# A conditioned rotation and a transformer block on one core: no copy of Z in the head, late z products behind the first qkv products, another order in the last stage

## The chip, the core and the metric

The kernel runs on one core of a Trainium2 chip. A core has engines that run side by side: TensorE (PE in the profile; its weight loads are PEld), VectorE (DVE), ScalarE (ACT), GpSimd (POOL) and SyncE (SP), which here only issues transfers. Each engine takes its own instructions in order, and the engines meet through semaphores. Matrix products read SBUF and leave their results in PSUM. The metric is the device time of one execution in microseconds (us), as the median of several executions.

## The reference

Two samples (B = 2) of T = 1024 tokens of width H = 288, and a condition vector for each.

```python
def L0(x, cond, P, W, b):                   # P: 288 x 64, D = 64
    U, _ = qr(P)
    v = silu(cond) @ W.T + b                # 2016 angles per sample
    R = expm(A(v))                          # A: skew-symmetric 64 x 64
    z = einsum('btn,nd->btd', x, U)
    return x + einsum('btd,nd->btn', z @ R - z, U)

def L1(x, c, ...):                          # 16 heads of 18
    sh, sc, g, sh2, sc2, g2 = split(silu(c) @ w_mod + b_mod, 6)
    q, k, v = split((ln(x) * (1 + sc) + sh) @ w_qkv + b_qkv)
    q, k = ln(q, g_q), ln(k, g_k)           # per head
    o = softmax(q @ k.T * 18 ** -0.5) @ v
    x = x + g * (o @ w_proj + b_proj)
    xn2 = ln(x) * (1 + sc2) + sh2
    h = gelu(xn2 @ w1 + b1)                 # width 1152
    return x + g2 * (h @ w2 + b2)
```

## The kernel before, in words

The kernel is written as five engine programs, each a list in a fixed order with its semaphore waits. Nothing is scheduled by a program: the order in the text is the order on the engine. It has a head and three stages.

**Head, 0 to about 101 us.** U is not formed by a QR routine. Z is the 64x64 matrix PᵀP, and it is eliminated column by column in PSUM (64 turns), while two more matrices, M and N, follow four turns behind it. In a turn `z_step(k)` on VectorE (L1463) takes the reciprocal of the pivot, writes row k of Z, halved, to `z_row` (L1473) and the column to `z_col` (L1475), and TensorE applies them in `update_z(k)` (L971 to 974). `m_step` and `update_mn` (L982 to 990) do the same for M and N. After every eighth column (k = 7, 15, ..., 63) `read_diagonal` (L1456) sums the diagonal of Z into `diag` (L1459) and copies the whole of Z out of PSUM into `z_rows` (L1461). GpSimd's `rows_of_r` (L521) waits for both, raises the diagonal to the power -0.5 (L527) and scales the rows with it into `R_half`, which M's pivots need. Between the updates TensorE runs other products after the table `EXTRAS`: z of batch 0 (`head_z0`, L1006 to 1016, products of 64x128), the rotation angles (`angles`, L993 to 1001), the matrix exponential and the modulation.

**First products, 101 to about 123 us.** z of batch 1, 24 products of `head_z0`, runs here, between the rotations of the first tiles (`rotate`), their turns into columns (`turn`, L1151 to 1158) and the second half of the modulation. ScalarE copies z out of PSUM (`keep_z0`), fills the slots that `rotate` reads (`fill_z`, L830), modulates the turned rows and casts them to fp16 (`modulate`, `cast`, L862). The qkv products are made of fp16 halves: high by high, high by low, low by high. `low_part` (L631) on GpSimd subtracts the high half from the fp32 values, once for the two full chunks and once for the remainder of 32 rows. TensorE's `step_a(0)` waits for that (`low_ready`) before the first qkv product (L1166).

**The rest of stage A, to about 184 us,** repeats this for 16 tiles of 128 tokens. **Stage B** is the attention: 8 groups of 4 heads, 32 units each; ScalarE's exponentials of 128x1024 set its pace and TensorE's products lie beside them.

**Last stage, about 421 us to the end.** Eight chunks of 256 tokens (two tiles, `j` = 0 and 1). In a chunk TensorE runs the up products of nine pieces of the hidden width (`c_up`, L1396 to 1404, seven products each), for which ScalarE computes the gelu in two steps (L945, L948) and VectorE subtracts the high half (`split_hid`, L1885); then come the down products of tile 0 and of tile 1 (`c_down`, L1414), 27 each, three a piece. Between them stand steps of the next chunk: `c_turn_o` behind up pieces 0 and 2, `c_project` behind pieces 5 and 7, `c_turn_x` (L1390, its turn at L1267) of tile 0 behind seven pieces of `c_down` of tile 0 and of tile 1 behind nine. On VectorE `c_residual` (L1887; the gate at L1854, the sum at L1859, the statistics at L1861 and L1866) stands behind the split of pieces 5 and 7, and behind the ninth come `c_normalise` of both tiles (L1868, writing `xn_c` at L1799 and L1800), `c_result` of tile 0 (L1892: it reads the down sum at L1894 and adds at L1899), `split_x` of both tiles (L1873: two casts, the subtraction of the remainder at L1880 and of the full chunks at L1881) and `c_result` of tile 1. ScalarE modulates the turned rows (L936) between. GpSimd prepares the residual with its bias (`c_inputs`, L718), and makes the low part of the turned attention output (`c_low`, L705).

Who waits for whom at a chunk's end: the turn of x needs the normalised rows, the modulation needs the turn, `split_x` needs the modulation, and the next chunk's first up product needs `split_x` of both tiles.

## Time and profile before

| | |
|---|---|
| median of 3 executions | 556.69 us (556.27 to 557.34) |
| the profiled execution, a fourth | 555.49 us |
| its span in the trace | 553.8 us |
| busy, PE | 531.6 us, 96% of the span |
| busy, PEld (beside PE) | 289.2 us, 52% |
| busy, DVE | 318.1 us, 57% |
| busy, ACT | 385.6 us, 70% |
| busy, POOL | 169.3 us, 31% |
| the chain that ended last | PE 36%, ACT 31%, issue 16%, DVE 13%, POOL 2% |

The span is what the hardware profiler recorded of one execution; all rows below come from that one. A row of the timeline gives the start from the span's beginning and the duration. An fp32 product shows as two records ("x2"), an fp16 product as one. Records on TensorE overlap, since its products are pipelined: the pitch from one start to the next, not the duration of one, is what a product costs in an unbroken queue.

### The profile page before, as it was taken

What the parts mean: (1) busy time and instruction counts of PE and PEld (TensorE: products, weight loads), DVE (VectorE), ACT (ScalarE), POOL (GpSimd) and SP (SyncE); (2) the same over time, 40 slices, a digit from 0 to 9 for tenths busy, and PEclk for the clock granted to TensorE, in tenths of its full rate; (3) what the DMA queues carried; (4) which work ended last, traced back from release to release, by engine and by line L of the source; (5) the groups of instructions that cost most, each with busy time, mean ns of one, the idle gap of its engine ahead of it and who ended that gap; (6) DMA issues with size and microseconds to landing.
All of it is one profiled execution on the core that took longest, in us unless ns stands there. A gap on an engine that the chain in (4) does not pass through costs nothing.

```text
span 553.8 us, 11980 instructions
## 1 busy us (share of the span) xinstructions
PE 531.6 (96%) x4372; PEld 289.2 (52%) x4372; DVE 318.1 (57%) x1101; ACT 385.6 (70%) x661; POOL 169.3 (31%) x344
## 2 busy tenths in 40 slices
PE   4999999999998999999999999999999999999997
PEld 3666886666665222222222322222227887888886
DVE  3788887448898613131323225334366778877783
ACT  1002210368876999999999999999996655666553
POOL 5626351247875500000000000002016444555420
PEclk9999999999999999999999999999999999999999
DMA  7949000830000000030000000030000000000000
GB/s 174 219 107 281 15 6 3 32 44 2 2 2 0 2 1 2 1 99 21 1 1 1 1 2 1 2 97 0 2 1 3 24 22 22 13 12 22 22 22 22
DMA packets 10662, 18.09 MB, mean 33 GB/s; under 512 B 2154, under 2 KB 8747, under 8 KB 10316
## 3 DMA queue, kind: packets, MB, share of 16 engines
q1 hardware_dynamic: 10604, 17.32, 14.1%
q8 instruction: 36, 0.59, 0.4%
q14 instruction: 22, 0.18, 0.1%
HBM read 14.29 MB, written 2.36 MB: 30 GB/s over the span
## 4 chain that ended last, share of the span: by engine, by line
PE 36%; ACT 31%; issue 16%; DVE 13%; POOL 2%; DMA 0%; ACTq 0%; SPq 0%; POOLq 0%; DVEq 0%
ACT arena L905 24%; PE ps L988 4%; PE ps L1403 3%; PE ps L974 3%; PE ps L1253 3%; PE ps L1414 3%; PE ps L1166 2%; ACT arena L945 2%; PE ps L1239 2%; PE ps L1016 2%; PE ps L990 2%; ACT arena L948 2%; PE ps L1095 1%; DVE arena L1880 1%; PE ps L1001 1%
## 5 line engine op out<-in xcount | busy, mean ns | idle before, releaser
L905 ACT ACTIVATE arena<-ps 128x1024 f32<-128x1024 f32 x256 | 235.0, 1292 | 0.8 <-PE ps L1239 0.7
L1253 PE MATMUL ps<-arena,v_op 128*32 128x512 f32 x1024 | 136.2, 604 | 0.4 <-ACT arena L905 0.4
L1239 PE MATMUL ps<-arena 64*128 64x512 f16 x512 | 84.7, 384 | 6.0 <-DVE qkn L1596 0.7
L1239 PEld LDWEIGHTS ps<-arena 64*128 64x128 f16 x512 | 20.4, 93 | 94.1 <-ACT arena L905 86.7
L1403 PE MATMUL ps<-arena 128*128 128x256 f16 x432 | 57.2, 272 | 0.5
L1663 DVE COPY o_acc<-ps 128x512 f32<-128x512 f32 x16 | 11.1, 691 | 79.4 <-PE ps L1253 79.4
L1414 PE MATMUL ps<-arena 128*128 128x288 f16 x288 | 56.5, 286 | 0.0
L659 POOL COPY v_op<-v_all 128x576 f32 (+1 forms) x8 | 5.4, 671 | 166.4 <-PE ps L1253 166.4
L945 ACT ACTIVATE arena<-ps,b_sb 128x256 f32<-128x256 f32 x72 | 33.4, 464 | 29.7 <-PE ps L1404 29.7
L1885 DVE TENSOR_TENSOR arena<-arena 128x256 f16<-128x256 f32 x72 | 38.1, 549 | 21.9 <-ACT arena L948 21.1
L1403 PEld LDWEIGHTS ps<-arena 128*128 128x128 f16 x432 | 41.4, 97 | 8.8 <-DVE arena L1881 2.7
L1166 PE MATMUL ps<-arena 128*128 128x288 f16 x192 | 42.6, 289 | 0.7 <-POOL arena L637 0.7
L1414 PE MATMUL ps<-v_all,arena 128*128 128x288 f16 x144 | 41.2, 286 | 0.0
L1253 PEld LDWEIGHTS ps<-arena,v_op 128*32 128x32 f32 x1024 | 20.3, 108 | 39.9 <-issue 38.3
L1620 DVE COPY arena<-ps 128x1024 f16<-128x1024 f16 x16 | 11.0, 689 | 38.0 <-PE ps L1173 38.0
L974 PE MATMUL ps<-z_row,arena 64*64 64x64 f32 x126 | 28.0, 324 | 4.4 <-DVE arena L1475 4.1
L1414 PEld LDWEIGHTS ps<-arena 128*128 128x128 f16 x288 | 28.2, 98 | 6.7
L948 ACT ACTIVATE arena<-arena 128x256 f16<-128x256 f32 x72 | 30.0, 417 | 2.3
L1166 PE MATMUL ps<-wqkv_low,arena 128*128 128x288 f16 x96 | 27.5, 287 | 0.0
L988 PEld LDWEIGHTS ps<-arena 64*64 64x64 f32 x126 | 18.3, 204 | 17.1 <-DVE arena L1495 13.2
L1173 PEld LDWEIGHTS ps<-ident,arena 128*128 128x128 f16 x256 | 14.4, 98 | 24.2 <-issue 23.3
L936 ACT ACTIVATE arena<-ps,mod_cols 128x128 f32<-128x128 f32 (+1 forms) x42 | 15.5, 450 | 16.2 <-PE ps L1268 16.2
(243 smaller groups left out, 967.7 us busy)
## 6 DMA issues: line engine op xcount, KB each, us to landing
arena<-in_W_fold SPq DMA_DIRECT2D x1, 2304.0 KB, 17.9
x_sb<-in_x SPq DMA_DIRECT2D x2, 1152.0 KB, 10.7
out<-arena SPq DMA_DIRECT2D x16, 144.0 KB, 1.8
arena<-in_w_mod SPq DMA_DIRECT2D x1, 1944.0 KB, 27.0
qkn<-in_w SPq DMA_DIRECT2D x1, 1296.0 KB, 6.5
qkn<-in_x_t SPq DMA_DIRECT2D x1, 1152.0 KB, 7.9
v_all<-in_x_t SPq DMA_DIRECT2D x1, 1152.0 KB, 7.8
qkn<-in_w SPq DMA_DIRECT2D x1, 1152.0 KB, 5.8
```

The source lines that it names most:

```text
L905: act.activation(prob[:, u % 8, :], ps[:, slot:slot + 2, :].rearrange("p a q -> p (a q)"), ACT.Exp, scale=HD ** -0.5).then_inc(exp_done, 1)
L936: ins = act.activation(xn2T[0:rows, c, P128 * j:P128 * j + P128], ps[0:rows, banks[2], P128 * c:P128 * c + P128], ACT.Identity, scale=mod_ ...
L945: act.activation(hid[:, m, :], ps[:, 3 + m % 3, 0:CH], ACT.Gelu_apprx_tanh, scale=1.0 / W_SCALE, bias=b1_sb[:, m:m + 1]).then_inc(h_ready, 1)
L948: act.activation(hid_h[:, m, :], hid[:, m, :], ACT.Copy).then_inc(hh_ready, 1)
L974: pe.matmul(Z[0:D, k + 1:k + 1 + D], z_col, z_row[:, k + 1:k + 1 + D], start=False, stop=False, skip_group_check=True).then_inc(z_ready, 1)
L988: pe.matmul(M[0:D, k + 1:D], cols, rows[:, k + 1:D], start=False, stop=False, skip_group_check=True).then_inc(m_ready, 1)
L1166: pe.matmul(to, xs[:, j, c, :], w[:, c, cols], start=(c == i == 0), stop=False)
L1239: mm = pe.matmul(ps[:, 2 * (n % SLOTS) + e, :], qk_op[rows, 1 - g % 2, 1, h, P128 * kt:P128 * kt + P128], qk_op[rows, 1 - g % 2, 0, h, 512 ...
L1253: mm = pe.matmul(ps[32 * h:32 * h + 32, PV, :], v_op[:, g % 2, kt, h, :], prob[:, (2 * w + h // 2) % 8, 512 * (h % 2):512 * (h % 2) + 512] ...
L1403: pe.matmul(to, w[:, c, cols], xs[:, c, :], start=(c == i == 0), stop=False)
L1414: mm = pe.matmul(ps[:, 6 + j, 0:H], h[:, m, tokens], w[:, m, :], start=(m == i == 0), stop=(m == FF - 1 and i == 2))
L1885: dve.tensor_tensor(hid_l[:, m, :], hid[:, m, :], hid_h[:, m, :], ALU.subtract).then_inc(hl_ready, 1)
```

## The change

**In the head** `read_diagonal` no longer copies Z. `z_row` gets two halves of its own, one for each block of eight columns in turn, GpSimd zeroes them once at the start, and `rows_of_r` scales the halved rows that `z_step` has written into the half of its block. It waits for the sum of the diagonal before the power and for the rows (`zrow_ready`) before the scaling.

**At the first products** z of batch 1 is split in two: ten of its 24 products stay where they were, 14 stand behind the first two thirds of tile 0's qkv products. ScalarE fills the z slots before the modulation is kept, and keeps the rest of z in its step for tile 0. VectorE makes the low part of tile 0 itself (`first_low`), the small subtraction ahead of the large one, and normalises tile 0 ahead of the modulation's columns. `low_part` waits for one step fewer between its two subtractions.

**In the last stage** the projections stand behind up pieces 4 and 6, the residuals behind the splits of pieces 3 and 5, the turn of tile 0 behind six pieces of down products. `c_normalise` of tile 0 stands behind the split of piece 6, that of tile 1 and `split_x` of tile 0 behind that of piece 8, ahead of `c_result` of tile 0.

```diff
@@ -281,10 +281,9 @@
 bf = sb("bf", [32, D])
-z_row = sb("z_row", [D, P128])
+z_row = sb("z_row", [D, 2, P128])
 z_col = head_sb(D, D)
 z_rcp = sb("z_rcp", [D, 1])
-z_rows = head_sb(D, D)
 diag = sb("diag", [D, 1])
@@ -516,6 +515,7 @@
 pool.memset(neg_half[:, :], -0.5).then_inc(eye_ready, 1)
+pool.memset(z_row[:, :, :], 0.0).then_inc(eye_ready, 1)
 n_rs = 0
@@ -523,11 +523,12 @@
 buf = (n_rs - 1) % 2
-pool.wait_ge(diag_ready, 2 * n_rs)
+pool.wait_ge(diag_ready, n_rs)
 pool.tensor_tensor(diag_rs[:, :], diag[:, :], neg_half[0:D, 0:1], ALU.pow).then_inc(diagrs_ready, 1)
...
 pool.tensor_tensor(diag_r[:, buf:buf + 1], diag[:, :], diag_rs[:, :], ALU.mult).then_inc(r_ready, 1)
-pool.tensor_scalar(R_half[:, buf, :], z_rows[:, :], diag_rs[:, 0:1], 0.5, ALU.mult, ALU.mult).then_inc(r_ready, 1)
+pool.wait_ge(zrow_ready, min(BLK * n_rs, D - 1))
+pool.tensor_scalar(R_half[:, buf, :], z_row[:, buf, 0:D], diag_rs[:, 0:1], None, ALU.mult).then_inc(r_ready, 1)

@@ -633,7 +634,7 @@
 pool.tensor_tensor(xT_l[:, j, :, :], xT[:, j, 0:2, :], xT_h[:, j, 0:2, :], ALU.subtract).then_inc(low_step, 1)
-pool.wait_ge(low_step, n + 1)
+pool.wait_ge(low_step, n)
 pool.tensor_tensor(xT_h[low, j, 2, :], xT[low, j, 2, :], xT_h[low, j, 2, :], ALU.subtract).then_inc(low_ready, 1)
@@ -664,8 +665,8 @@
     layer_rstd(n, n % 2)
-    if n > 0:
-        low_part(n - 1, n - 1)
+    if n == 2:
+        low_part(1, 1)
 tiles_of(step_a)
@@ -830,10 +831,10 @@

-keep_mod(1)
 act.wait_ge(z0_ready, NT // 4)
...
     fill_z(n, n)
+keep_mod(1)
 act.wait_ge(k_psum, 1)
@@ -866,13 +867,10 @@
 act.wait_ge(modcol_ready, 8)
-for q in range(NT // 4, NT // 4 + 2):
-    keep_z0(q)
+keep_z0(NT // 4)
 for n in range(2):
...
     cast(n, n)
-    keep_z0(NT // 4 + 2 + n)
-act.wait_ge(z0_ready, NT // 2)

@@ -882,6 +880,10 @@
 act.activation(qk_sq, ps[:, Q_BANK[j]:Q_BANK[j] + 2, 0:H], ACT.Square).then_inc(sq_ready, 1)
+if n == 0:
+    for q in range(NT // 4 + 1, NT // 2):
+        keep_z0(q)
+    act.wait_ge(z0_ready, NT // 2)
 if batch[2] is not None:
@@ -961,7 +963,7 @@
     pe.matmul(Z[0:D, 0:D], P_sb[:, c, :], P_sb[:, c, :], start=(c == 0), stop=(c == NC - 1))
-pe.wait_ge(eye_ready, 1)
+pe.wait_ge(eye_ready, 2)
 eye = eye2[0:D, :]
@@ -971,7 +973,7 @@
 pe.wait_ge(zcol_ready, k + 1)
-pe.matmul(Z[0:D, k + 1:k + 1 + D], z_col, z_row[:, k + 1:k + 1 + D], start=False, stop=False,
+pe.matmul(Z[0:D, k + 1:k + 1 + D], z_col, z_row[:, k // BLK % 2, k + 1:k + 1 + D], start=False, stop=False,
           skip_group_check=True).then_inc(z_ready, 1)
@@ -1186,16 +1188,12 @@
 pe.wait_ge(k_ready, 5)
-for n in range(z0_late + 2, z0_late + 2 * NC):
+for n in range(z0_late + 2, z0_late + 5):
     head_z0(n)
...
     rotate(n, n % 2, 0)
-for n in range(z0_late + 2 * NC, z0_late + 3 * NC):
-    head_z0(n)
 turn(1)
-for n in range(z0_late + 3 * NC, NT // 2 * NC):
-    head_z0(n)
 pe.wait_ge(modcol_ready, 12)
@@ -1207,6 +1205,9 @@
 qkv(n, j, 1)
+if n == 0:
+    for i in range(z0_late + 5, NT // 2 * NC):
+        head_z0(i)
 if j == 1:
@@ -1428,14 +1429,14 @@
             c_turn_o(n0 + 3, 1)
-        if m == 5:
+        if m == 4:
             c_project(n0 + 2, 0)
-        if m == 7:
+        if m == 6:
             c_project(n0 + 3, 1)
-c_down(c_no, 0, range(7))
+c_down(c_no, 0, range(6))
 if b_next is not None:
     c_turn_x(n0 + 2, 0)
-c_down(c_no, 0, range(7, FF))
+c_down(c_no, 0, range(6, FF))
 if b_next is not None:
@@ -1458,7 +1459,6 @@
                          op0=ALU.mult, op1=ALU.add, accum_out=diag[:, :]).then_inc(diag_ready, 1)
-dve.tensor_copy(z_rows[:, :], Z[0:D, 0:D]).then_inc(diag_ready, 1)

@@ -1470,7 +1470,7 @@
 dve.reciprocal(z_rcp[:, :], Z[0:D, k:k + 1]).then_inc(zrcp_ready, 1)
-dve.tensor_scalar(z_row[:, k + 1:k + 1 + D], Z[0:D, k + 1:k + 1 + D], 0.5, None, ALU.mult).then_inc(zrow_ready, 1)
+dve.tensor_scalar(z_row[:, k // BLK % 2, k + 1:k + 1 + D], Z[0:D, k + 1:k + 1 + D], 0.5, None, ALU.mult).then_inc(zrow_ready, 1)
 dve.wait_ge(zrcp_ready, k + 1)
@@ -1623,13 +1623,21 @@

+def first_low():
+
+    low = slice(2 * REM, 3 * REM)
+    dve.wait_ge(cast_ready, 1)
+    dve.tensor_tensor(xT_h[low, 0, 2, :], xT[low, 0, 2, :], xT_h[low, 0, 2, :], ALU.subtract)
+    dve.tensor_tensor(xT_l[:, 0, :, :], xT[:, 0, 0:2, :], xT_h[:, 0, 0:2, :], ALU.subtract).then_inc(low_ready, 1)
+
 rotated(0, 0)
...
 first_mean(1, 1)
+normalise(0, 0)
 modulation_columns(1)
-normalise(0, 0)
 normalise(1, 1)
+first_low()
 rotated(2, 0)
@@ -1901,17 +1909,19 @@
     split_hid(c_no, m)
-    if b_next is not None and m == 5:
-        c_residual(n0 + 2, 0, b_next, c_no + 1)
-    if b_next is not None and m == 7:
-        c_residual(n0 + 3, 1, b_next, c_no + 1)
-if b_next is not None:
-    for j in range(2):
-        c_normalise(n0 + 2 + j, j)
+    if b_next is not None:
+        if m == 3:
+            c_residual(n0 + 2, 0, b_next, c_no + 1)
+        if m == 5:
+            c_residual(n0 + 3, 1, b_next, c_no + 1)
+        if m == 6:
+            c_normalise(n0 + 2, 0)
+        if m == 8:
+            c_normalise(n0 + 3, 1)
+            split_x(n0 + 2, 0)
 c_result(n0, 0, b, c_no)
 if b_next is not None:
-    for j in range(2):
-        split_x(n0 + 2 + j, j)
+    split_x(n0 + 3, 1)
 c_result(n0 + 1, 1, b, c_no)
```

TensorE at the first products, before. L1016 is `head_z0`, L1156 and L1158 are the turn of x, L1148 is `rotate`, L1166 is a qkv product:

```order
L1016 MATMUL ps<-v_all,arena 64x128 x8
L1156 MATMUL ps<-ident,xn_c 128x128 x2
L1158 MATMUL ps<-ident,xn_c 32x128 x3
L1148 MATMUL ps<-arena 128x288 x2
L1016 MATMUL ps<-v_all,arena 64x128 x6
L1156 MATMUL ps<-ident,xn_c 128x128 x2
L1158 MATMUL ps<-ident,xn_c 32x128 x3
L1016 MATMUL ps<-v_all,arena 64x128 x6
L1166 MATMUL ps<-arena 128x288
L1166 MATMUL ps<-wqkv_low,arena 128x288
```

The same place after the change (L1018 is `head_z0`, L1158 and L1160 the turn, L1150 `rotate`, L1168 and L1169 the qkv products):

```order
L1018 MATMUL ps<-v_all,arena 64x128 x6
L1158 MATMUL ps<-ident,xn_c 128x128 x2
L1160 MATMUL ps<-ident,xn_c 32x128 x3
L1150 MATMUL ps<-arena 128x288 x2
L1158 MATMUL ps<-ident,xn_c 128x128 x2
L1160 MATMUL ps<-ident,xn_c 32x128 x3
L1168 MATMUL ps<-arena 128x288
```

The three groups of z products around the two turns, eight, six and six, have become one of six ahead of the first turn, and the qkv products follow the second turn directly.

Behind the first two thirds of tile 0's qkv products, after the change, stand the others of them, ahead of the turn of tile 2:

```order
L1168 MATMUL ps<-wqkv_low,arena 128x288
L1168 MATMUL ps<-arena 128x288
L1169 MATMUL ps<-arena 128x288
L1018 MATMUL ps<-v_all,arena 64x128 x14
L1158 MATMUL ps<-ident,xn_c 128x128 x2
L1160 MATMUL ps<-ident,xn_c 32x128 x3
L1168 MATMUL ps<-arena 128x288
```

Fourteen z products stand here that stood ahead of the first qkv product.

VectorE in the middle of a chunk of the last stage, before. L1885 is the split of a hidden piece, L1854 to L1866 the residual of tile 1, L1799 and L1800 the normalised rows, L1894 and L1899 the result, L1877 to L1881 the split of x:

```order
L1885 TENSOR_TENSOR arena<-arena 128x256 x2
L1854 SCALAR_TENSOR_TENSOR x_cur<-ps,gate 128x288
L1859 TENSOR_TENSOR x_cur<-x_cur,x_sb 128x288
L1861 BN_STATS stats<-x_cur 128x6
L1866 BN_AGGR mean_var<-stats 128x2
L1885 TENSOR_TENSOR arena<-arena 128x256
L1799 TENSOR_SCALAR xn_c<-x_cur,mean_var,rstd 128x288
L1800 TENSOR_SCALAR xn_c<-x_cur,mean_var,rstd 128x64
L1799 TENSOR_SCALAR xn_c<-x_cur,mean_var,rstd 128x288
L1800 TENSOR_SCALAR xn_c<-x_cur,mean_var,rstd 128x64
L1894 SCALAR_TENSOR_TENSOR arena<-ps,gate 128x288
L1899 TENSOR_TENSOR arena<-arena 128x288
```

The same work after the change (L1893 the split of a hidden piece, L1862 to L1874 the residual of tile 1, L1807 and L1808 the normalised rows, L1885 to L1889 the split of x, L1902 the result):

```order
L1862 SCALAR_TENSOR_TENSOR x_cur<-ps,gate 128x288
L1867 TENSOR_TENSOR x_cur<-x_cur,x_sb 128x288
L1869 BN_STATS stats<-x_cur 128x6
L1874 BN_AGGR mean_var<-stats 128x2
L1893 TENSOR_TENSOR arena<-arena 128x256
L1807 TENSOR_SCALAR xn_c<-x_cur,mean_var,rstd 128x288
L1808 TENSOR_SCALAR xn_c<-x_cur,mean_var,rstd 128x64
L1893 TENSOR_TENSOR arena<-arena 128x256 x2
L1807 TENSOR_SCALAR xn_c<-x_cur,mean_var,rstd 128x288
L1808 TENSOR_SCALAR xn_c<-x_cur,mean_var,rstd 128x64
L1885 CAST arena<-arena 96x128
L1886 CAST arena<-arena 128x2x128
```

The residual of tile 1 has moved ahead of two more splits of hidden pieces, the normalised rows of tile 0 ahead of two, and a split of x now stands between the normalised rows of tile 1 and the result of tile 0.

## Rows read from the trace of the kernel before

**Rows 1.** View of line L1461: operation, durations in ns (least, median, most), starts.

```profile
L1461 DVE COPY arena<-ps x8: 209/210/214, 12.6 to 89.5; 64x64 f32<-64x64 f32 x8
```

**Rows 2.** Timeline, VectorE, head: start us, us, engine, line, operation, out<-in, shapes.

```profile
23.99 0.21 DVE L1461 COPY arena<-ps 64x64 f32<-64x64 f32 x1
24.13 0.15 DVE L1472 RECIPROCAL z_rcp<-ps 64x1 f32<-64x1 f32 x1
```

**Rows 3.** Chain that ended last, in order of time, head: start us, us, what.

```profile
24.80 0.39 PE ps L974 x2
...
89.91 0.57 POOL diag_rs L527
```

**Rows 4.** Timeline, GpSimd, start of the kernel.

```profile
1.91 0.52 POOL L534 MEMSET o_tok<- 64x512 f32 x1
```

**Rows 5.** Window: us, busy PE PEld DVE ACT POOL, clock, DMA share, GB/s.

```profile
110.00:118.00 8.00, 8.00 (x56) 4.56 (x53) 3.48 (x10) 5.24 (x17) 3.52 (x9) 1.00 0.68 76
```

**Rows 6.** Timeline, TensorE, first products.

```profile
114.56 0.69 PE L1156 MATMUL ps<-ident,xn_c 128*128 128x128 f32 x2
...
115.76 1.55 PE L1016 MATMUL ps<-v_all,arena 96*64 96x128 f32 x12
117.24 0.42 PE L1166 MATMUL ps<-arena 128*128 128x288 f16 x1
...
118.17 0.29 PE L1166 MATMUL ps<-wqkv_low,arena 128*128 128x288 f16 x1
...
119.40 0.38 PE L1156 MATMUL ps<-ident,xn_c 128*128 128x128 f32 x2
```

**Rows 7.** Timeline, ScalarE, filling of z slots and cast of tile 0.

```profile
101.44 0.63 ACT L830 ACTIVATE arena<-arena 64x128 f32<-64x128 f32 x2
...
113.45 0.29 ACT L862 ACTIVATE arena<-arena 96x128 f16<-96x128 f32 x1
```

**Rows 8.** Timeline, TensorE, end of a chunk of the last stage.

```profile
445.61 0.29 PE L1414 MATMUL ps<-arena 128*128 128x288 f16 x1
446.03 0.44 PE L1267 MATMUL ps<-ident,xn_c 128*128 128x128 f32 x2
...
450.54 0.29 PE L1414 MATMUL ps<-v_all,arena 128*128 128x288 f16 x1
450.66 0.29 PE L1414 MATMUL ps<-arena 128*128 128x288 f16 x1
451.02 0.83 PE L1403 MATMUL ps<-arena 128*128 128x256 f16 x6
```

**Rows 9.** Timelines of ScalarE, GpSimd and VectorE, same chunk's end; [idle <-releaser].

```profile
446.61 1.14 ACT L936 ACTIVATE arena<-ps,mod_cols 128x128 f32<-128x128 f32 x3 [2.34 <-PE ps L1268]
...
448.38 0.91 POOL L718 TENSOR_TENSOR arena<-x_cur,gate_bias 128x288 f32<-128x288 f32 x1 [2.23 <-DVE arena L1899]
...
447.35 0.46 DVE L1894 SCALAR_TENSOR_TENSOR arena<-ps,gate 128x288 f32<-128x288 f32 x1 [0.51 <-PE ps L1414]
...
448.67 0.77 DVE L1880 TENSOR_TENSOR arena<-arena 32x128 f16<-32x128 f32 x1
449.45 0.43 DVE L1881 TENSOR_TENSOR arena<-arena 128x256 f16<-128x256 f32 x1
449.79 0.21 DVE L1877 CAST arena<-arena 96x128 f16<-96x128 f32 x1
...
450.24 0.28 DVE L1880 TENSOR_TENSOR arena<-arena 32x128 f16<-32x128 f32 x1
```

**Rows 10.** Timeline, VectorE, splits of hidden pieces in the next chunk.

```profile
456.25 2.24 DVE L1885 TENSOR_TENSOR arena<-arena 128x256 f16<-128x256 f32 x3 [0.60 <-ACT arena L948]
...
459.98 0.72 DVE L1885 TENSOR_TENSOR arena<-arena 128x256 f16<-128x256 f32 x2
```

**Rows 11.** Timelines of GpSimd and TensorE at the first chunk's start.

```profile
421.01 0.49 POOL L705 TENSOR_TENSOR arena<-arena 32x128 f16<-32x128 f32 x1
...
421.17 0.82 PE L1403 MATMUL ps<-arena 128*128 128x256 f16 x6
```

## The prediction

> **What bounds the kernel now.** I read the page first. TensorE is busy in nearly all of the 40 slices, so most of the kernel is a queue of work on one engine, and an edit pays only where TensorE waits, where it runs slowly, or where the elimination in the head makes every engine wait for another. So I read three places in the timelines: the head (to 101 us), the stretch up to the first qkv products (101 to 123), and one chunk of the last stage. The sums are made against the profiled execution: 555.49 us, of which its span is 553.8 and 1.7 lie around it. It is the fastest of the four executions shown; the median of the others is 556.69, 1.20 more.
>
> **Head: the copy of Z.** Eight times, at every eighth column, VectorE copies Z (210 ns each) [rows 1]. Its next instruction starts 0.14 us behind the copy's start (23.99, 24.13) [rows 2], so that much leaves the queue. What hangs on it is the column of Z that TensorE multiplies next: TensorE starts the update of Z at 24.80, behind VectorE, then the angle products and the update of M in order [rows 3]. There is little slack, so 0.14 us arrives at the end of that turn. The last read, at column 63, has no Z update behind it; there GpSimd's power of the diagonal (89.91) is on the chain and TensorE waits for its result [rows 3], and GpSimd now starts when the diagonal is summed, not when the copy is done: again 0.14. One of the eight has TensorE itself as the later one, for which I take half. Sum 7 x 0.14 + 0.07 = **1.0 us** less. What is added: a memset of z_row on GpSimd ahead of the first mask (one of twice its size takes 0.52 us there) [rows 4], and a wait of GpSimd for z_row, which VectorE writes in the two instructions behind the diagonal, while GpSimd's power alone takes 0.57 [rows 3]. I cost both at nothing: the first mask has the load of P and the first product as cover, the wait has the power. If the cover is gone, the memset costs at most 0.3 once, and the wait the 0.21 of a copy in each block, 1.7 in all. The head lies between a gain of 1.1 and a loss of 0.9.
>
> **First products.** TensorE has no gap here: busy for 8.00 of the 8 us from 110 to 118 [rows 5]. The z products of batch 1 before the first qkv product are 4 + 8 + 6 + 6 of them, each two records; the change moves 14 of 20 late ones (28 records) behind the qkv products of tile 0. Twelve records take 1.48 us to the next row (115.76 to 117.24) [rows 6], so 28 take 3.46. ScalarE fills two z slots (0.63 us together) ahead of the copy that TensorE waits for [rows 7]; they now run earlier, where ScalarE is idle. Its gain lies between 0 and 0.63; two transposes stand ahead of that wait on TensorE, so I take 0.17. TensorE would be free for the first qkv product at 117.24 - 3.46 - 0.17 = 113.61. What is late next is the low part of tile 0. Its cast ends on ScalarE at 113.74 [rows 7], and follows the turn of x, which comes 0.62 sooner (four z records fewer ahead of it and the 0.17): 113.12. VectorE then splits in place of GpSimd, in 0.28 + 0.43 us (the small operation without its collision, 450.24, and the large one, 449.45, as in the last stage) [rows 9]: 113.93 with the signals. So the first product starts at 113.93 in place of 117.24, **3.31 sooner**, and 0.3 of the room is a new wait.
>
> The 28 records still have to run. At this point I had to choose. Until about 118.1 TensorE works at half the later rate: the same pair of transposes takes 0.69 us at 114.56 and 0.38 at 119.40, and a product's record falls from 0.42 to 0.29 between 117.24 and 118.17 [rows 6]: the two levels of 1.2 and 2.4 GHz (the column of the granted clock reads 1.00 here too and doesn't show it) [rows 5]. Before it rose, TensorE had worked for 8 us and more without a gap on fp32 products, then 0.9 us on full fp16 ones. I take it that the fp16 products bring the rise, so that it comes again 0.9 us behind the first of them, at 114.8. Then the z products run at the high level, in 0.55 of their time: 1.90 us, and the sum is 3.31 - 1.90 = **1.4 us** less. For each microsecond by which the rise comes later, 0.5 is lost; with all of them slow it is 3.31 - 3.46, a loss of 0.15. The later tiles are an unbroken queue on TensorE and shift as a whole, and the attention stage, bound by ScalarE's exponentials, starts sooner by as much.
>
> The Trainium skill (TensorE: Matmul & The Clock Gate, Part 1) says that the clock is held at half by default and released once the engine has been busy for a while. The rows disagree in part, since the unbroken fp32 work did not release it; a release tied to the busy time alone is a rival below.
>
> **Last stage.** TensorE waits twice in a chunk. At 446.03 it turns x, where the product before started at 445.61 and holds it for 0.12 (the pitch of these products, 450.54 to 450.66): 0.30 us for the normalised rows [rows 8]. At 451.02 the next chunk's up products start, 0.24 us after the queue was free (450.66 + 0.12) [rows 8]: for VectorE's last split. If both went, that is 0.54 for each of 7 boundaries, 3.8 us. The first does go: projections and residuals come a piece or two sooner, and VectorE's queue gets shorter: three subtractions of hid take 2.24 us while GpSimd works, two take 0.72 when it rests [rows 10]. The residual now stands in that stretch and two subtractions leave it; of its four operations only one reads two operands of SBUF. Laid out from the rows, the normalised rows are ready about 0.4 us before the turn.
>
> What is late next is the split. The turn is one piece sooner in the down products (0.37) and without its 0.30 of waiting: 0.67 sooner. Behind it is a chain that had slack before. From the turn's start it takes 0.53 until ScalarE starts (446.03 to 446.61, less the 0.05 by which a pair behind a wait is slower, 0.44 against 0.38) [rows 6, 8, 9], 1.14 for its three operations [rows 9], an estimated 0.03 to VectorE, 1.23 for the split of a tile and the signal to TensorE (449.79 to 451.02) [rows 8, 9], and between them 2.53 for the result of tile 0 and the other split (447.35 to 449.88) [rows 9]: 5.48 us with 0.02 between the parts. Before, from turn to next chunk, it was 4.99 (446.03 to 451.02) [rows 8]. So the chunk shrinks by 0.67 - 0.49 = **0.18**, and TensorE waits 0.4 at its start. The 2.53 holds a collision: GpSimd adds the bias from 448.38 for 0.91, and VectorE's small subtraction, 0.28 elsewhere, takes 0.77 [rows 9]. Since the result of tile 0 again stands right ahead of a split, it comes again.
>
> The Trainium skill (SBUF — State Buffer, two separate sides) calls the port pair that VectorE and GpSimd share an exclusive lock, which a two-input VectorE operation waits for. The trace agrees (0.77 against 0.28); were the port shared without a wait, the chain would be 0.49 shorter and the first rival would hold.
>
> In the first chunk GpSimd is later: its low part starts at 421.01 and takes 0.49, while the projection could now go at 421.17 [rows 11]; with 0.15 for the signal TensorE waits 0.48 there. This boundary loses 0.67 - 0.48 - 0.49 = -0.30. Sum: 6 x 0.18 - 0.30 = **0.8 us** less.
>
> **Sum.** 1.0 + 1.4 + 0.8 = 3.2 us. The profiled execution would take 552.3; against the median, 556.69 - 3.2 = **553.5 us**. If the place of the rise varies between executions, the median moves from it by some tenths either way.
>
> **Rivals.**
> (a) The last stage's chain is shorter than I make it, since GpSimd's addition falls elsewhere and the 0.49 is gone. Then TensorE's queue bounds the chunk: 6 x 0.54 + 0.06 = 3.3 in place of 0.8 (in the first chunk the 0.54 less 0.48), total 5.7, 551.0 us. For: all other slack is there. Against: the order result, split is as before. Chance 0.15.
> (b) The rise is not tied to the fp16 products but to TensorE's busy time, or comes some 3 us behind them. Then the middle gives -0.15 and the total is 1.0 - 0.15 + 0.8 = 1.65: 555.0 us. For: it is a single rise in a single trace. Against: the long busy stretch without it. Chance 0.20.
> (c) Slower: the residual in GpSimd's busy stretch. Three subtractions lose 1.16 there (2.24 against 3 x 0.36), 0.39 each [rows 10]. If all four operations of the residual lose as much, the normalised rows come 1.56 us later; 0.4 is slack, so each turn slips by 1.16 and six chunks take 6 x (1.16 - 0.18) = 5.9 more, the first 0.3, with head and middle 2.4 less: 560.5 us. It decides the sign once the slip is over 0.5 a chunk. Against: a PSUM source goes unhindered in the same stretch. Chance 0.07.
> (d) The head gives nothing, since another engine's wait ends last in each block: 554.5. Chance 0.08.
>
> **How the numbers follow.** My forecast has 0.50. What can be told from no change is 0.2%, 1.1 us. Forecast, (a) and (d) are faster, 0.73; of (b) three quarters, 0.15, as its 1.65 is near the bound: faster 0.82, less something for what I overlook, 0.78. Same: the rest of (b) and small losses, 0.14. Slower: (c) and a remainder, 0.08. The range leaves out (c) and the far side of (b): 550.8 to 555.6.
>
> **What would show it.** Right: no copy, and turns at columns 7 to 63 shorter by 0.14; the first qkv product some 4.3 us sooner, and z products behind it at 0.068 a record; in the chunk no wait before the first turn, but about 0.4 us before the up products, with VectorE as the releaser and a small subtraction of 0.77 in front; a period shorter by 0.18. Wrong: z products at 0.12 a record (b), a period shorter by 0.54 without a wait (a), or a residual stretched over GpSimd's copies (c).

## The result: 553.68 us in place of 556.58, and the profile after

| | before | after |
|---|---|---|
| median of 5 executions | 556.58 us (556.27 to 557.34) | 553.68 us (552.51 to 553.90) |
| ratio, 95% interval | | 0.9952 (0.9933 to 0.9970) |
| profiled execution, its span | 555.49, 553.8 us | 552.51, 550.7 us |
| busy PE, DVE, ACT, POOL | 531.6, 318.1, 385.6, 169.3 us | 529.3, 315.3, 386.4, 169.3 us |

The forecast was 553.5. The total fits better than its terms do. Both traces are cut at the same five instructions, and the pieces add up to the difference of the spans. The first z product lies behind TensorE's wait for ScalarE's filling of the z slots, so the forecast's 0.17 for that filling, part of its 1.4 for the first products, stands here in the head's row:

| stretch (profiled executions) | before | after | less | forecast |
|---|---|---|---|---|
| start to VectorE's first column of Z (P arrives sooner) | 4.99 | 4.87 | 0.12 | |
| to the first z product of batch 1 (head) | 99.89 | 99.23 | 0.66 | 1.2 (1.0 + 0.17) |
| to the qkv products of tile 1 (first products) | 15.19 | 14.03 | 1.16 | 1.2 (1.4 - 0.17) |
| to the first exponential | 58.91 | 58.96 | -0.05 | 0 |
| first to last exponential (attention) | 234.62 | 234.91 | -0.29 | 0 |
| to the end (last stage) | 140.16 | 138.75 | 1.41 | 0.8 |
| sum | | | 3.01 | 3.2 |

**Head.** Timeline of VectorE, changed kernel, at column 15, the place of [rows 2]:

```profile
23.60 0.21 DVE L1460 CUSTOM_DVE_ANT_0 arena<-ps,eye 64x64 f32<-64x64 f32 x1
23.74 0.08 DVE L1460 DVE_READ_ACCUMULATOR2_ANT diag<- 64x1 f32 x1
23.74 0.16 DVE L1472 RECIPROCAL z_rcp<-ps 64x1 f32<-64x1 f32 x1
```

The reciprocal starts where the copy did. Column by column, by the starts of TensorE's updates of Z, the changed trace gains 0.12 to 0.14 us at columns 7, 15, 23, 47 and 55, less at 39 (0.09) and nothing that lasts at 31: 0.60 up to column 50. Then it loses 0.35 us at one column:

```profile
73.96 0.23 DVE L1499 SCALAR_TENSOR_TENSOR arena<-ps,pivot_rcp,o_tok 64x23 f32<-64x23 f32 x1 [0.31 <-issue]
```

Everything this instruction needs is there (the reciprocal started at 73.34), no semaphore is late, and the profile names no engine. The trace of before has no such row. (The last instruction of column 50 alone starts 0.10 us sooner still; counted from it the loss reads 0.45, the value in the expectation of e8_shifted_program.) At the last column of Z the gain is 0.39 us; the last read of the diagonal adds 0.13 (GpSimd's power), and the matrices behind it start 0.49 us sooner. The other 0.17 of the 0.66 come at one place near the head's end. TensorE, before, then changed:

```profile
101.63 0.69 PE L1110 MATMUL ps<-ident,o_acc 128*128 128x128 f32 x2
102.42 0.69 PE L1136 MATMUL ps<-qkn,Winv 64*64 64x128 f32 x2
```

```profile
101.02 0.69 PE L1112 MATMUL ps<-ident,o_acc 128*128 128x128 f32 x2
101.64 0.69 PE L1138 MATMUL ps<-qkn,Winv 64*64 64x128 f32 x2
```

From one row to the next it is 0.79 us before and 0.62 after: ScalarE now fills the z slots earlier, and the copy that TensorE needs comes in time. This is the 0.17 of the forecast, and it belongs to the first products: 0.49 us are the head's, 1.33 theirs.

**First products.** Timeline of TensorE, changed kernel, the places of [rows 6]:

```profile
112.03 0.66 PE L1158 MATMUL ps<-ident,xn_c 128*128 128x128 f32 x2
...
113.44 0.40 PE L1168 MATMUL ps<-arena 128*128 128x288 f16 x1 [0.17 <-DVE arena L1631]
113.63 0.45 PE L1168 MATMUL ps<-wqkv_low,arena 128*128 128x288 f16 x1
113.87 0.60 PE L1168 MATMUL ps<-arena 128*128 128x288 f16 x2
114.31 0.29 PE L1168 MATMUL ps<-wqkv_low,arena 128*128 128x288 f16 x1
...
115.63 1.85 PE L1018 MATMUL ps<-v_all,arena 96*64 96x128 f32 x28
117.41 0.44 PE L1158 MATMUL ps<-ident,xn_c 128*128 128x128 f32 x2
```

The first qkv product waits for VectorE's low part, the wait that was forecast. The records fall from 0.45 to 0.29 about 0.8 us behind it, and the 28 z records take 1.78 us.

**Attention.** Windows of the changed kernel (us, busy PE PEld DVE ACT POOL, granted clock, DMA share, GB/s):

```profile
176.00:179.00 3.00, 1.54 (x13) 0.35 (x9) 2.25 (x5) 2.99 (x4) 0.64 (x1) 1.00 0.00 0
180.00:182.00 2.00, 2.00 (x10) 0.30 (x10) 1.84 (x3) 2.00 (x3) 1.84 (x3) 0.50 0.06 12
183.00:186.00 3.00, 3.00 (x26) 0.59 (x24) 3.00 (x5) 3.00 (x4) 2.76 (x3) 1.00 0.00 0
```

and the first two of them before:

```profile
176.00:179.00 3.00, 2.44 (x32) 1.86 (x29) 2.94 (x6) 2.04 (x4) 0.43 (x1) 1.00 0.00 0
180.00:182.00 2.00, 1.11 (x8) 0.30 (x8) 0.17 (x1) 2.00 (x4) 1.75 (x3) 1.00 0.04 8
```

At the attention's start TensorE waits several times. TensorE, changed kernel:

```profile
177.22 0.39 PE L1240 MATMUL ps<-arena 64*128 64x512 f16 x2 [0.68 <-DVE arena L1620]
178.34 1.35 PE L1240 MATMUL ps<-arena 64*128 64x512 f16 x6 [0.73 <-DVE qkn L1596]
```

Behind them it runs at 1.2 GHz (0.50) for some 3.4 us. The trace of before has the same two waits (0.67 and 0.73) and no low stretch. In all 13 traces of this document the two go together: the five without a low stretch take 234.62 us from first to last exponential, the eight with one 234.91 to 236.25. That is where the 0.29 us went.

**Last stage.** TensorE, VectorE and GpSimd at a chunk's end, changed kernel, the places of [rows 8, 9]:

```profile
443.73 0.29 PE L1415 MATMUL ps<-arena 128*128 128x288 f16 x1
443.85 0.38 PE L1268 MATMUL ps<-ident,xn_c 128*128 128x128 f32 x2
...
448.79 0.29 PE L1415 MATMUL ps<-arena 128*128 128x288 f16 x1
449.23 0.83 PE L1404 MATMUL ps<-arena 128*128 128x256 f16 x6
```

```profile
446.31 0.43 DVE L1889 TENSOR_TENSOR arena<-arena 128x256 f16<-128x256 f32 x1
446.65 0.45 DVE L1902 SCALAR_TENSOR_TENSOR arena<-ps,gate 128x288 f32<-128x288 f32 x1
...
447.97 0.76 DVE L1888 TENSOR_TENSOR arena<-arena 32x128 f16<-32x128 f32 x1
448.74 0.43 DVE L1889 TENSOR_TENSOR arena<-arena 128x256 f16<-128x256 f32 x1
```

```profile
447.68 0.91 POOL L719 TENSOR_TENSOR arena<-x_cur,gate_bias 128x288 f32<-128x288 f32 x1 [4.20 <-DVE arena L1907]
```

The turn follows the product before it in its pitch, the up products come 0.32 us after the queue is free (448.79 + 0.12), and the small subtraction meets GpSimd's addition and takes 0.76. The period is 16.89 us (432.34, 449.23, 466.12, ...); before it was 17.17 five times and 16.98 the last.

### The profile page after: what moved, and what is told of

It reads as the page before. It is cut to its first block, busy times and chain, and to the rows that moved or that the text cites. A ratio compares the mean times of both kernels' runs of the same rounds, so it can differ in the third digit from the quotient of the medians.

```text
span 550.7 us, 11971 instructions
## 1 busy us (share of the span) xinstructions
PE 529.3 (96%) x4372; PEld 287.7 (52%) x4372; DVE 315.3 (57%) x1095; ACT 386.4 (70%) x661; POOL 169.3 (31%) x343
## 4 chain that ended last, share of the span: by engine, by line
PE 48%; ACT 26%; issue 15%; DVE 8%; POOL 3%; DMA 0%; ACTq 0%; SPq 0%; POOLq 0%; DVEq 0%
ACT arena L907 22%; PE ps L1404 8%; PE ps L1254 4%; PE ps L1415 4%; PE ps L990 4%; PE ps L1240 3%; PE ps L976 3%; PE ps L1168 2%; PE ps L992 2%; PE ps L1275 2%; PE ps L1018 2%; ACT arena L938 1%; PE ps L1405 1%; PE ps L1097 1%; PE ps L1003 1%
## 5 line engine op out<-in xcount | busy, mean ns | idle before, releaser
L1893 DVE TENSOR_TENSOR arena<-arena 128x256 f16<-128x256 f32 x72 | 36.3, 526 | 21.0 <-ACT arena L950 20.8
L1168 PE MATMUL ps<-arena 128*128 128x288 f16 x192 | 42.6, 288 | 0.9 <-POOL arena L638 0.7
L719 POOL TENSOR_TENSOR arena<-x_cur,gate_bias 128x288 f32<-128x288 f32 x16 | 13.5, 845 | 47.5 <-DVE arena L1907 40.6
L1168 PE MATMUL ps<-wqkv_low,arena 128*128 128x288 f16 x96 | 27.5, 287 | 0.0
## 6 DMA issues: line engine op xcount, KB each, us to landing
x_sb<-in_x SPq DMA_DIRECT2D x2, 1152.0 KB, 10.9
```

What stands on the lines that cost most here:

```text
L1168: pe.matmul(to, xs[:, j, c, :], w[:, c, cols], start=(c == i == 0), stop=False)
L1893: dve.tensor_tensor(hid_l[:, m, :], hid[:, m, :], hid_h[:, m, :], ALU.subtract).then_inc(hl_ready, 1)
```

## The experiments

### One part at a time

**e1_head.**

```diff
-pool.wait_ge(diag_ready, 2 * n_rs)
+pool.wait_ge(diag_ready, n_rs)
...
-dve.tensor_copy(z_rows[:, :], Z[0:D, 0:D]).then_inc(diag_ready, 1)
...
```

> The kernel before with the head's part of the change alone (no copy of Z, the halved rows read in its place). Theory: each of the eight reads of the diagonal is shorter by the 0.13 us that separates the copy's start from the next instruction, so each later turn of the elimination comes 0.13 us sooner, 1.0 us in all, 555.6 us in place of 556.6. In the changed kernel's trace the steps are there, but VectorE lost 0.45 us at column 51 in a wait that no engine causes (released by issue). If that wait belongs to this instruction sequence, it shows here too, and the gain is 0.5 to 0.6 us; if it is an accident of one execution, the gain is 1.0. Rival (the read is hidden behind another engine): within 0.1 us of before, no steps.

Measured: 555.31 us against 556.3, ratio 0.9994 (0.9978 to 1.001; the medians alone would give 0.9982). The time alone decides nothing. The trace does: from the first column to the first z product 99.37 us, 0.52 less than before, with the steps and with the loss at column 51 (row at 74.01, 0.32 us of issue). The loss belongs to this instruction sequence, and 0.5 us is what the head's part gives. The trace also shows something unexpected. TensorE, e1_head:

```profile
114.00 0.69 PE L1157 MATMUL ps<-ident,xn_c 128*128 128x128 f32 x2
...
115.14 0.88 PE L1017 MATMUL ps<-v_all,arena 96*64 96x128 f32 x12
115.95 0.30 PE L1167 MATMUL ps<-arena 128*128 128x288 f16 x1
```

Twelve z records take 0.81 us to the next row, where they took 1.48 in [rows 6]. TensorE's level rose ahead of any fp16 product.

**e2_middle.**

```diff
 qkv(n, j, 1)
+if n == 0:
+    for i in range(z0_late + 5, NT // 2 * NC):
+        head_z0(i)
...
+first_low()
...
```

> The kernel before with the part at the first qkv products alone. Theory: the first qkv product starts 3.0 us sooner (117.2 to 114.2), TensorE's clock rises some 0.7 us behind it, the 28 late z records take 1.8 us in place of 3.5, and the products of tile 1 start 1.2 us sooner: 555.4 us. Rival (the rise is tied to the time or to TensorE's busy time, not to the fp16 products): the rise stays near 118, the z records take 3.4 us and the time is that of before within 0.2 us. If TensorE's clock falls at the start of the attention as in the changed kernel, 0.3 us of the 1.2 are given back.

Measured: 555.21 us, ratio 0.9985 (0.9974 to 0.9996). In the trace the first qkv product starts at 113.90, the level rises 1.4 us behind it, the z records take 1.78, and the stretch is 14.37 us, 0.8 less than before. TensorE's wait near the head's end is gone here too: with the head's work unchanged, the first z product comes 0.24 us sooner behind the first column, in e3_last, which has neither part, 0.10. The attention has a low stretch and takes 235.08.

**e3_last.**

```diff
-c_down(c_no, 0, range(7))
+c_down(c_no, 0, range(6))
...
+if m == 3:
+    c_residual(n0 + 2, 0, b_next, c_no + 1)
...
```

> The kernel before with the last stage's part alone. Theory: TensorE's wait for the turn of x goes (0.30 us a chunk), one of about 0.3 us appears ahead of the next chunk's up products, the period falls from 17.17 to 16.89 us, the first boundary loses 0.1 us: 1.4 us less, 555.2 us. Rival (the shorter period comes from the earlier parts' effect on clock or transfers, not from the order here): period 17.17, no gain.

Measured: 554.88 us, ratio 0.9979 (0.9963 to 0.9995); the period is 16.89 us at all six boundaries. So this gain comes from the order alone. This trace is also the worst for TensorE's level. TensorE at the first products of e3_last, whose order is that of before:

```profile
117.05 0.42 PE L1166 MATMUL ps<-arena 128*128 128x288 f16 x1
...
119.91 0.45 PE L1166 MATMUL ps<-arena 128*128 128x288 f16 x1
...
121.32 0.30 PE L1166 MATMUL ps<-arena 128*128 128x288 f16 x1
```

The rise comes 3.9 us behind the first fp16 product, and the low stretch of the attention is twice as long, some 6.8 us (window of e3_last, 0.50 throughout):

```profile
184.00:188.00 4.00, 4.00 (x20) 0.33 (x12) 4.00 (x5) 3.64 (x5) 3.77 (x5) 0.50 0.03 6
```

Its exponentials take 236.25 us from first to last.

### What bounds the last stage

**e4_split_first.**

```diff
-c_result(n0, 0, b, c_no)
 if b_next is not None:
     split_x(n0 + 3, 1)
+c_result(n0, 0, b, c_no)
 c_result(n0 + 1, 1, b, c_no)
```

> The changed kernel with VectorE's result of tile 0 behind the split of x of tile 1 in place of ahead of it. Theory (VectorE's chain of split, result, split with its collision with GpSimd's addition bounds the boundary): the split of tile 1 ends some 1.0 to 1.3 us sooner, TensorE's wait ahead of the up products (0.32 us) goes at all seven boundaries, the period is 16.57 us and the time 551.4 us, 2.2 us under the changed kernel. Rival (ScalarE's modulation of tile 1 or a signal is next, within 0.1 us): the period stays above 16.8 and the gain is under 0.7 us.

Measured: 551.32 us, ratio 0.9912 (0.9893 to 0.9931). TensorE, then VectorE, of e4_split_first:

```profile
449.92 0.29 PE L1415 MATMUL ps<-v_all,arena 128*128 128x288 f16 x1
...
450.17 0.82 PE L1404 MATMUL ps<-arena 128*128 128x256 f16 x6
```

```profile
448.24 0.22 DVE L1885 CAST arena<-arena 96x128 f16<-96x128 f32 x1 [0.25 <-ACT arena L938]
448.38 0.28 DVE L1886 CAST arena<-arena 128x256 f16<-128x256 f32 x1
448.70 0.28 DVE L1888 TENSOR_TENSOR arena<-arena 32x128 f16<-32x128 f32 x1
449.00 0.43 DVE L1889 TENSOR_TENSOR arena<-arena 128x256 f16<-128x256 f32 x1
```

The split ends at 449.43, before the queue is free, the subtraction takes 0.28, since GpSimd's addition now runs at 450.36, and the up products follow in their pitch. The period is 16.57 us. So VectorE's chain bounded the boundary, and the second wait was only a matter of which of two steps stands first. It is the time of rival (a), by another way: not the collision alone, but the whole step (0.87) and the collision (0.48) left the chain.

### What sets TensorE's level

**e5_fp16_early.**

```diff
+pe.wait_ge(wqkv_split, 1)
+for _ in range(12):
+    pe.matmul(ps[:, V_BANK, 0:H], wqkv_high[:, 0, 0:P128], wqkv_high[:, 0, 0:H], start=True, stop=True)
 rotation_of(0)
```

> The changed kernel with twelve fp16 products of 128x288 added on TensorE right behind the head, ahead of the first rotation; their result is written to a bank of PSUM that is free there and overwritten later, so the output is unchanged. It tells what raises TensorE's clock. Theory (fp16 products bring the rise): it comes about 0.9 us behind the first of the added ones, near 103.5, the products between 104 and 113 run at half their durations, and the first qkv product starts at the same time or up to 2 us sooner although 1.8 us of work were added. Rival (the rise is tied to TensorE's busy time or to a fixed time, or needs a later state): the added products take 0.24 us each, 2.9 us, the fp32 products keep their durations, and the kernel is 2 to 3 us slower than the changed one.

Measured: 554.18 us, ratio 0.9966 (0.9952 to 0.9980), against 0.9952 for the changed kernel: the same within the intervals. TensorE of e5_fp16_early:

```profile
102.95 2.60 PE L1145 MATMUL ps<-arena 128*128 128x288 f16 x12
105.48 0.75 PE L1148 MATMUL ps<-Pt_sb,qkn 64*128 64x288 f32 x2
...
110.33 0.44 PE L1162 MATMUL ps<-ident,xn_c 128*128 128x128 f32 x2 [0.97 <-DVE xn_c L1588]
...
112.46 0.41 PE L1162 MATMUL ps<-ident,xn_c 128*128 128x128 f32 x2 [0.66 <-ACT arena L854]
...
113.86 0.28 PE L1172 MATMUL ps<-arena 128*128 128x288 f16 x1 [0.64 <-DVE arena L1635]
```

The level rises near 104.9, 1.9 us behind the first added product and nine microseconds sooner than in any trace without them (114.3 at the earliest), and stays up over eight microseconds of fp32 products. The engine that had no gap now waits three times, 2.27 us together: at the high level ScalarE and VectorE bound this stretch.

**e6_more_late.**

```diff
-for n in range(z0_late + 2, z0_late + 5):
+for n in range(z0_late + 2, z0_late + 3):
...
-    for i in range(z0_late + 5, NT // 2 * NC):
+    for i in range(z0_late + 3, NT // 2 * NC):
```

> The changed kernel with 18 in place of 14 z products behind the first qkv products. Theory (each product moved across the rise takes 0.068 us a record in place of 0.123): 8 more records give 0.45 us less, unless the turn of tile 0 waits for its normalised rows; then TensorE is idle there and the gain is nothing. Rival (the late products cost as much as the early ones): no gain and no wait.

Measured: 554.07 us, ratio 0.9961 (0.9947 to 0.9975). TensorE of e6_more_late:

```profile
109.36 0.69 PE L1158 MATMUL ps<-ident,xn_c 128*128 128x128 f32 x2 [0.67 <-DVE xn_c L1584]
```

The turn of tile 0 waits 0.67 us for its normalised rows, more than the 0.45 that was to be gained, and the time is that of the changed kernel. In the profiled execution the rise came 2.7 us behind the first fp16 product.

**e7_warm_start**, on e4_split_first (`fill` is 64x128 in fp16).

```diff
+def fillers(n):
+    for _ in range(n):
+        pe.matmul(ps[:, 7, 0:P128], fill, fill, start=True, stop=True)
...
+fillers(24)
 pe.wait_ge(p_loaded, 32)
...
+if it < 5:
+    fillers(3)
```

> The version with the split of tile 1 first (551.3 us), with 24 fp16 products of 128x128 on TensorE while it waits for the load of P, and three more behind each of the first five updates of Z; their result is overwritten later. It tells whether the head, which runs at 1.2 GHz throughout, can run at 2.4. Theory (fp16 products bring the rise and fp32 products hold it, as between 105 and 113 us in the run with twelve early ones): the level rises within 4 us, the fp32 records of the head fall from 0.40 to about 0.25 us, and the head ends some microseconds sooner. Rival (the small fp32 products of the head do not hold it): it rises, if at all, for some microseconds, and the head ends within 0.5 us of where it did; the start of the elimination may be late by up to 1 us.

Measured: 551.75 us, ratio 0.9914 (0.9887 to 0.9941). The level does not rise. TensorE of e7_warm_start:

```profile
1.00 2.74 PE L968 MATMUL ps<-arena 64*128 64x128 f16 x24 [1.00 <-POOL arena L515]
3.67 0.90 PE L974 MATMUL ps<-arena 96*64 96x64 f32 x6
```

Twenty-four products of 128 columns take 2.67 us to the next row, 0.11 each, and the elimination's records stay what they were. It is inconclusive on whether the head could hold the high level, since it never reached it.

**e9_filled_waits**, on e4_split_first: six products of 128x128 in each of three waits at the attention's start.

```diff
+def fillers(n):
+    for _ in range(n):
+        pe.matmul(ps[:, CHAIN, 0:P128], ident16[:, :], ident16[:, :], start=True, stop=True)
...
+if g == 0 and v == 1:
+    fillers(6)
 scores(g, 2 * v)
+if g == 0 and v in (0, 2):
+    fillers(6)
 scores(g, 2 * v + 1)
```

> The version with the split of tile 1 first, with 18 fp16 products of 128x128 put into TensorE's three waits at the attention's start. Theory (the low granted clock near 180 us, seen in every trace but that of before, follows these waits): it doesn't fall there, and the 256 exponentials take 234.6 us from first to last in place of 235.1 to 236.3; 0.5 to 1.6 us less than the same kernel without them, 550 to 551 us. Rival (the fall is independent of the waits, or the products delay the scores): the low stretch is still there or the exponentials take 235 us and more, no gain.

Measured: 550.91 us, ratio 0.9901 (0.9873 to 0.9928). Window of e9_filled_waits:

```profile
180.00:182.00 2.00, 1.91 (x20) 0.67 (x18) 1.26 (x2) 2.00 (x3) 1.92 (x3) 1.00 0.01 4
```

The level stays up and the exponentials take 234.62 us, as before. One trace would not settle it, since before and e7_warm_start had no fall without any filling. The mean granted clock, which is on record for every execution, does: it is 0.997 or lower where a trace has the low stretch, and 0.999 or 1.000 where it has none.

| kernels | executions | at 0.997 or lower |
|---|---|---|
| filled waits (this one and the two below) | 14 | 0 |
| unfilled, z products late (the changed kernel, e2_middle, e4_split_first to e8_shifted_program) | 39 | 35 |
| unfilled, z products early (before, e1_head, e3_last) | 78 | 20 |

So filling the waits removes the fall. The table also shows that the fall is rare before and comes nearly always in kernels with the part at the first products (e2_middle alone: 10 of 11), although TensorE's waits at the attention's start are the same. What links the two is open; as a cost the fall belongs to that part.

**e11_z_early**, on e9_filled_waits: the z products and ScalarE's copies back in the order of before.

```diff
+for n in range(z0_late + 2 * NC, z0_late + 3 * NC):
+    head_z0(n)
 turn(1)
+for n in range(z0_late + 3 * NC, NT // 2 * NC):
+    head_z0(n)
...
-if n == 0:
-    for i in range(z0_late + 5, NT // 2 * NC):
-        head_z0(i)
```

> The version with the filled waits, with all z products and ScalarE's copies back where the kernel before has them; VectorE's low part of tile 0 stays. It measures what the move of the 14 z products is worth, apart from the rest. Theory from the traces so far (the place of the rise varies between executions, from 0.9 us ahead of the first qkv product to 3.9 us behind it): the stretch from the first z product to the products of tile 1, 14.0 to 15.3 us with the move (six traces, mean 14.4), is 14.0 to 16.6 without it (three traces, mean 15.3); so 0.8 us is lost on average, and the median is 551.7 us. The prediction's 1.4 us with its fixed place of the rise would give 552.3.

Measured: 551.75 us, ratio 0.9916 (0.9899 to 0.9933), against 550.91 with the z products late. The difference of the medians is 0.8; the intervals overlap, so by time alone it is not shown. In this trace the rise came 0.8 us ahead of the first qkv product, and the stretch is 14.08 us, not longer than with z late (14.33).

**e10_z_early_filled**: e11_z_early with the twelve products of e5_fp16_early.

> The same with twelve fp16 products of 128x288 ahead of the first rotation. In the run that had them with the z products late, TensorE's level rose 2.4 us behind the first of them and held over eight microseconds of fp32 products, but TensorE then waited 2.3 us for ScalarE and VectorE. Theory: the z products now run at the high level inside these waits; the products of tile 1 start 1.5 us sooner than with z late (116.7 in place of 118.2), 549.3 us. Rival (the waits grow by what the z products take, since ScalarE's copies of z are on the path): no sooner than 118, 551 us.

Measured: 549.28 us (four executions of 548.85 to 549.33, one of 554.52, which stays unexplained: its mean granted clock is 1.000), ratio 0.9893 (0.9853 to 0.9933). It has the lowest median of all, 2.5 us under e11_z_early, which differs by the twelve products alone. With the one long execution the intervals overlap; the other four lie under all five of e11_z_early (550.02 to 552.10). TensorE of e10_z_early_filled:

```profile
106.61 0.66 PE L1017 MATMUL ps<-v_all,arena 96*64 96x128 f32 x8
...
110.78 0.44 PE L1161 MATMUL ps<-ident,xn_c 128*128 128x128 f32 x2 [0.75 <-DVE xn_c L1596]
...
114.51 0.30 PE L1171 MATMUL ps<-arena 128*128 128x288 f16 x1
```

The z products fill two of the three waits, and the products of tile 1 start at 117.47, 0.7 us sooner than in e5_fp16_early, not 1.5: TensorE waits for normalised rows once more, 0.34 us at 116.75.

### The loss at column 51

**e8_shifted_program**, on e4_split_first.

```diff
+for i in range(6):
+    dve.memset(junk[:, 8 * i:8 * i + 8], 0.5)
```

> The version with the split of tile 1 first, with six small memsets added at the start of VectorE's program, where it is idle. They put back the six instructions that are missing ahead of column 51 since the copies of Z went. Theory (the 0.45 us that every kernel without the copies loses at column 51 hangs on the place of an instruction in VectorE's program, and the old place fell into idle time): the loss goes from column 51, and the head ends up to 0.45 us sooner, or it appears at another column. Rival (it hangs on time, or on what the other engines do there): it stays at column 51.

Measured: 551.02 us, ratio 0.9904 (0.9876 to 0.9932). VectorE of e8_shifted_program, at column 51 and behind the last column of Z:

```profile
73.89 0.23 DVE L1501 SCALAR_TENSOR_TENSOR arena<-ps,pivot_rcp,o_tok 64x23 f32<-64x23 f32 x1
...
90.24 0.22 DVE L1501 SCALAR_TENSOR_TENSOR arena<-ps,pivot_rcp,o_tok 64x10 f32<-64x10 f32 x1 [0.33 <-issue]
```

The loss has left column 51 and appears later in the program (0.33 us at 90.24), with a smaller one earlier (0.20 at 36.86). It hangs on the place of instructions in VectorE's program, and moving them moves it. The head gains nothing by it (99.46 us). What VectorE waits for is not in these traces; that it fetches instructions there is a guess that wasn't tried.

### The level in all traces

Rise: from the start of the first qkv product. Stretch: first z product of batch 1 to the products of tile 1, where no fp16 products were added ahead.

| trace | z products | rise, us | rise behind the first z product, us | stretch, us | exponentials, us |
|---|---|---|---|---|---|
| before | early | +0.9 | 13.3 | 15.19 | 234.62 |
| e1_head | early | -0.9 | 10.7 | 14.03 | 235.08 |
| e3_last | early | +3.9 | 16.3 | 16.64 | 236.25 |
| e11_z_early | early | -0.8 | 10.9 | 14.08 | 234.62 (filled) |
| after | late | +0.8 | 10.1 | 14.03 | 234.91 |
| e2_middle | late | +1.4 | 10.7 | 14.37 | 235.08 |
| e4_split_first | late | +1.3 | 10.6 | 14.30 | 236.25 |
| e7_warm_start | late | +3.7 | 13.0 | 15.33 | 234.62 |
| e8_shifted_program | late | +1.4 | 10.7 | 14.35 | 235.08 |
| e9_filled_waits | late | +1.4 | 10.7 | 14.33 | 234.62 (filled) |

The mean stretch is 14.99 us with z early and 14.45 with z late. The place of the rise moves the stretch by up to 2.6 us, more than the whole move of z products is worth.

Compare the two orders at one place of the rise, counted from the first z product. At 10.7 to 10.9 us the stretch is 14.03 and 14.08 with z early and 14.33 to 14.37 with z late; at 13.3 and 13.0 it is 15.19 and 15.33. So the late order gains nothing by itself, and each microsecond by which the rise comes later costs some 0.45 us in either. What the late order can gain, it gains by an earlier rise. The rise came at 10.1 to 10.7 in five of six late traces, and at 10.7, 10.9, 13.3 and 16.3 in the early ones: too few to show that the order brings it.

## Why the prediction came out, and which of its steps did not

- **Head, 1.0 forecast, 0.49 measured.** The price of a copy (0.13 against 0.14) and its arrival at the end of the turn were right, and the memset and GpSimd's wait cost nothing, as argued. At column 31, where TensorE is the later one, nothing was gained in place of half. The step that failed is the assumption that nothing else changes on VectorE: with the copies gone, 0.35 us are lost at column 51, where the trace of before loses nothing. The sum is 0.60 - 0.35 + 0.14 (column 55), and with 0.13 at the last read 0.52; 0.49 of it reaches the end.
- **First products, 1.4 forecast, 1.33 measured.** The 0.17 for ScalarE's filling came out (0.79 against 0.62). Behind it the first qkv product was forecast 3.14 us sooner and came 3.02 sooner; the wait for VectorE's low part was 0.17 us in place of 0.3. The cost of the z records at the high level was right (1.78 against 1.90). The step that failed is "so that it comes again 0.9 us behind the first of them", said of the rise and the fp16 products. It came 0.8 behind it in the profiled execution, but from 0.9 ahead to 3.9 behind in the others, so the agreement was luck. The gain is that of a rise 3.2 us sooner (10.1 against 13.3 behind the first z product), and at equal places of the rise there is none. Of rival (b), a steady 3 us behind the first fp16 product did not happen, but a rise in the midst of fp32 work did (e1_head, e11_z_early), and its price for a rise that doesn't move with the fp16 products, a loss of 0.15, is near what the table shows (0.14 to 0.34). The Trainium skill (TensorE: Matmul & The Clock Gate, Part 1) says that the same kernel has different numbers of products at the low level from run to run. The traces agree: before and e3_last have the same TensorE program up to here, with the rise at 0.9 and at 3.9 us, and over all traces from none to all fourteen of tile 0's first fp16 products ran at the low level.
- **Last stage, 0.8 forecast, 1.41 measured.** The mechanism was right at each point: the first wait gone, the chain turn, modulation, split, result, split, the collision at 0.76 us, and a wait ahead of the up products. Two sizes were off. The chain is 5.38 us (443.85 to 449.23), not 5.48: I added the full duration of the first split, though the result starts 0.09 us before its end (446.65 against 446.74). Five boundaries gain 0.28 in place of 0.18 and the last 0.09. The first boundary loses 0.10 in place of 0.30, since the wait for GpSimd's low part there is shorter (0.22 idle in the profile, about 0.38 with the pitch, against 0.48).
- **The attention** was put at nothing ("starts sooner by as much"). It gave back 0.29 us, and up to 1.6 in others (236.25 against 234.62). This is no accident of one trace: four of the changed kernel's five executions have the low stretch, and 11 of 54 of the kernel before.
- Rivals (a), (c) and (d) fell: the collision did come again; the residual's addition, the one of its operations with two operands in SBUF, took 0.46 to 0.50 us in this chunk's busy stretch of GpSimd and at most 0.70 in any, against 0.46 undisturbed; the head's steps are there.
- Two sums of the prediction are off without weight: its chances 0.73 and 0.15 make 0.88, not 0.82, and four z records and the 0.17 make 0.66, not 0.62.

The errors were -0.5, -0.1, +0.6 and -0.3 us, and they cancel. The 553.5 against 553.68 is closer than the method deserves; the range was the honest part.

## What to carry to other kernels

When a wait goes, lay out the next chain to its end and see which step on it nobody is waiting for: here one swapped line brought more than the three edits of the last stage. A difference of half a microsecond between two single traces may be the place of a clock step; compare several traces, or the stretch on either side of it. And compare two orders at the same place of the step before calling the order the cause. And if an engine has no gap but runs at the low level, look whether its neighbours could follow at the high one before pricing anything at the shorter duration.

## What the hardware showed that I had not expected

- TensorE at 1.2 GHz, read from its records (the column of the granted clock says 1.00 there), through some 100 us of fp32 products, and then a rise within fp32 work in two traces.
- Behind twelve fp16 products of 128x288 the level rose within 1.9 and 3.0 us (two traces), and it then held over eight microseconds of fp32; behind 24 of 64x128 in 2.7 us it did not (one trace).
- A fall to 0.50 behind two waits of 0.7 us at the attention's start, 3.4 us long in six traces and 6.8 in two. It costs 0.3 to 1.6 us although ScalarE sets the pace there, and fp16 products put into the waits remove it (0 of 14 executions).
- A loss of 0.35 us on VectorE that goes with a place in its program and with no semaphore. What it waits for stays open.
